# Moving rotary key sums, a first scaling and the first row maxima between engines and places in a four-stage kernel

**Profiler page.** The page is one execution under the profiler, slowest core; times in us unless marked ns, Lnnn a source line. Parts: engine busy times, 40 slices in busy tenths (PEclk is TensorE's granted clock), DMA queues, the critical chain, the costliest instruction groups (busy, mean ns, idle before and its releaser), DMA issues.

```text
span 447.3 us, 10317 instructions
## 1 busy us (share of the span) xinstructions
PE 389.3 (87%) x4249; PEld 240.4 (54%) x4249; DVE 271.4 (61%) x575; ACT 162.7 (36%) x359; POOL 118.7 (27%) x225
## 2 busy tenths in 40 slices
PE   0588996589979999998996598999999899999896
PEld 0455563474433466546873356776676545555554
DVE  1585987638862943565569888888987613225212
ACT  1224333052324211120110357888787467121210
POOL 7855999250031211002310100221123021020000
PEclk9859999756989999999997589999999799999999
DMA  6799411120011699717867607443500000000001
GB/s 185 230 292 278 138 36 35 37 90 4 13 54 46 189 328 264 228 27 200 149 160 126 153 17 158 89 84 72 108 3 4 5 3 1 0 1 26 21 1 47
DMA packets 51154, 43.63 MB, mean 98 GB/s; under 512 B 5504, under 2 KB 49956, under 8 KB 51108
## 3 DMA queue, kind: packets, MB, share of 16 engines
q1 hardware_dynamic: 48700, 40.85, 35.2%
q0 software_dynamic: 640, 1.80, 1.3%
q10 hardware_dynamic: 1768, 0.33, 0.4%
HBM read 36.22 MB, written 6.45 MB: 95 GB/s over the span
## 4 chain that ended last, share of the span: by engine, by line
PE 65%; DVE 15%; POOL 8%; DMA 4%; issue 3%; ACT 3%; SPq 1%; DVEq 0%; POOLq 0%; ACTq 0%
PE PS L1126 7%; PE PS L1356 7%; PE PS L1235 6%; PE PS L1336 6%; PE PS L1250 5%; PE PS L1185 5%; PE PS L1075 4%; PE PS L1021 3%; DVE MX L1669 3%; PE PS L1106 3%; DMA X<-in_x_dram 3%; PE PS L1140 2%; POOL SA L552 2%; PE PS L1269 2%; POOL R L562 2%
## 5 line engine op out<-in xcount | busy, mean ns | idle before, releaser
L814 ACT ACTIVATE R<-PS 128x512 f32<-128x512 f32 x128 | 74.1, 601 | 32.4 <-PE PS L1235 30.1
L1669 DVE TENSOR_REDUCE MX<-PS 128x4 f32<-128x1024 f32 x64 | 77.2, 1219 | 11.5 <-PE PS L1185 11.0
L1235 PE MATMUL PS<-R 75*32 75x256 bf16 x768 | 40.0, 290 | 4.9 <-DMA R<-MR 4.9
L1250 PE MATMUL PS<-R 128*32 128x256 f32 x512 | 40.2, 390 | 1.0 <-ACT R L823 1.0
L527 POOL TENSOR_TENSOR RSB<-RSA,MH 128x2 f32<-128x2 f32 (+3 forms) x19 | 13.8, 728 | 88.2 <-DVE RSA L1448 50.3
L1185 PE MATMUL PS<-R 72*32 72x256 bf16 x768 | 32.9, 297 | 4.1 <-DVE MX L1669 3.8
L1805 DVE TENSOR_TENSOR R<-PS,R 128x512 f32<-128x512 f32 x16 | 11.0, 690 | 40.8 <-ACT R L861 40.8
L1126 PE MATMUL PS<-R 128*128 128x256 bf16 x288 | 33.1, 273 | 2.6 <-issue 2.0
L626 POOL TENSOR_TENSOR X<-X,R 128x256 f32<-128x256 f32 x8 | 5.8, 730 | 109.1 <-ACT R L836 109.1
L1356 PE MATMUL PS<-WG,R 128*128 128x256 f32 x128 | 31.4, 390 | 1.2 <-DVE R L1805 1.2
L1126 PEld LDWEIGHTS PS<-R 128*128 128x128 bf16 x288 | 28.0, 98 | 7.6 <-issue 3.6
(11 more groups left out here) (268 smaller groups left out, 721.2 us busy)
## 6 DMA issues: line engine op xcount, KB each, us to landing
R<-kparts_d SPq DMA_DIRECT2D x24, 192.0 KB
WG<-in_L_ffn_w_gate_up_dram SPq DMA_DIRECT2D x6, 704.0 KB, 9.5
R<-in_L_ffn_w_gate_up_dram SPq DMA_DIRECT2D x6, 704.0 KB, 12.8
R<-qparts_d SPq DMA_DIRECT2D x18, 192.0 KB
WD<-in_L_ffn_w_down_dram SPq DMA_DIRECT2D x6, 352.0 KB
R<-in_L_ffn_w_down_dram SPq DMA_DIRECT2D x6, 352.0 KB
R<-kpad_d SPq DMA_DIRECT2D x1, 2048.0 KB, 9.0
kparts_d<-SA SPq DMA_DIRECT2D x4, 384.0 KB, 2.8
```

What stands on the lines that cost most here:

```text
L814: act.activation(PX[:, G % 4, H % 2].rearrange("p m n -> p (m n)"), PS[:, H % 2, :], ACT.Exp, scale=sc).then_inc(p_ok, 1)
L1235: last = pe.matmul(PS[32 * j:32 * j + 32, H % 2, m * L:m * L + L], KST[b % NPLACE][0:SROWS, h, k0:k0 + 32], QST[b % NPLACE][0:SROWS, h, :] ...
L1250: last = pe.matmul(PS[32 * j:32 * j + 32, 6, 0:L], V32[:, b % 2, m, 4 * q + j, :], PX[:, (2 * Q + j // 2) % 4, j % 2, m, :], start=(m == 0 ...
L1669: dve.tensor_reduce(MX[:, 2 * (M % UN):2 * (M % UN) + 2, :].rearrange("p h m -> p (h m)"), PS[:, bk:bk + 2, :].rearrange("p a n -> p (a n) ...
```

**Timings so far.**

| what | us |
|---|---|
| time, median of three | 447.45 (447.26 to 450.12) |
| profiled execution's own time, and its span | 448.99, 447.3 |
| busy: PE, VectorE, ScalarE, GpSimd | 389.3, 271.4, 162.7, 118.7 |
| chain that ended last: PE, VectorE, GpSimd, DMA | 65%, 15%, 8%, 4% of the span |
| one row maximum (L1669, 64 of them) | 1.219 |
| last sum of a convolution head on VectorE, start and length | 82.30, 1.23 |
| scaling of two blocks on ScalarE (L721) | 1.10 |

**Reference program.**

```python
x = x + tanh(g_xattn[0]) * conv_attention(ctx, ctx, layernorm(x))      # 16 heads, long convolution
x = x + tanh(g_ffn[0])   * moe(layernorm(x))                           # 32 experts, top 6, capacity 48, and a shared expert
x = x + tanh(g_xattn[1]) * rotary_attention(layernorm(x), ctx, ctx)    # 16 heads of 8, softmax over 256
x = x + tanh(g_ffn[1])   * lowrank_moe(x)                              # 8 experts, top 2, rank 128
...
# rotary_attention, keys and queries alike:
k = Wk @ key + bk
k = k * freqs[0] + rotate_half(k) * freqs[1]
scores = einsum('bdhn,bdhm->bhnm', q, k) / sqrt(8)
prob = softmax(scores, axis=-1)
```

**Patch.** The rotary sums of two of the four key pairs go from GpSimd to VectorE (`keysum`), and their matmuls to other heads (`KEYS`). The first layer norm's scaling goes from VectorE to ScalarE. The last tile's product of the expert loop gets a PSUM bank of its own (`y_bank`), and parts of the combining are placed around it. The first eight of the ten early row maxima are placed between the last two batches' combining matmuls, and the queries' turning and its banks are moved accordingly. The loads of the last block's weights are issued later.

```diff
-        QBANK = (6, 4, 0)
+        QBANK = (6, 0, 0)
+        KEYS = (1, 4, 8, 12)
+        def y_bank(k):
+            return 7 if k == KT0 - 1 else 5
+        def smax_bank(M):
+            return 4 if M % 2 == 0 else 6 if M < UN else 2
...
             sp.wait_ge(y_pe, KT0)
-            sp.dma_start(WA, wa.rearrange("e (k p) r -> p e k r", p=P)).then_inc(ld_ab, 16)
-            sp.dma_start(WB, wb.rearrange("e p n -> p e n")).then_inc(ld_ab, 16)
...
             stack(3, "q")
+            sp.dma_start(WA, wa.rearrange("e (k p) r -> p e k r", p=P)).then_inc(ld_ab, 16)
             for b in range(B):
...
+                if b == 1:
+                    sp.dma_start(WB, wb.rearrange("e p n -> p e n")).then_inc(ld_ab, 16)
...
             kv_head(0)
-            root(0, B)
+            root(0, B, True)
             for h in range(1, NH):
                 kv_head(h)
-                if h >= 5 and h % 3 == 2:
-                    kmul(h // 3 - 1)
-                if h >= 6 and h % 3 == 0:
-                    kpart(h // 3 - 2, 0)
-                if h >= 7 and h % 3 == 1:
-                    kpart(h // 3 - 2, 1)
+                if h == 8:
+                    kmul(1)
+                if h in (5, 9, 13):
+                    kpart(h // 4 - 1, 0)
+                if h in (6, 10, 14):
+                    kpart(h // 4 - 1, 1)
+            kmul(QC - 1)
+            kpart(QC - 1, 0)
             kpart(QC - 1, 1)
...
+            act.wait_ge(ln_pow, 1)
+            for b in range(B):
+                ins = act.activation(XN[:, b, :], X[:, b, :], ACT.Identity, bias=NB[:, b:b + 1], scale=RS[:, b:b + 1])
+                if b % HB == HB - 1:
+                    ins.then_inc(ln_ok, 1)
...
-                if 1 <= h and h % 3 == 1 and h // 3 < QC:
-                    rope_mm(h // 3, 0, CTX, kp_pe, kp_free, 6)
+                if h in KEYS:
+                    rope_mm(KEYS.index(h), 0, CTX, kp_pe, kp_free, 6)
...
+                if k == KT0 - 1:
+                    first_pair([k - 2])
                 at_turn(k)
...
-                if k >= 8:
+                if 8 <= k < KT0 - 1:
                     first_pair([k - 2])
+            for k in range(2):
+                combine(k, 2)
+            down(KT0 - 1)
             first_pair([KT0 - 2])
-            down(KT0 - 1)
+            for k in range(2, 6):
+                combine(k, 2)
...
             first_pair([KT0 - 1]).then_inc(mo_pe, 1)
-            for b in range(2, B):
+            for k in range(6, KT0):
+                combine(k, 2)
+            pe.wait_ge(ln_ok, LN3 + 1)
+            rope_mm(0, 2, XN, qp_pe, None, QBANK[0])
+            for b in range(3, B - 2):
                 for k in range(KT0):
                     last = combine(k, b)
                 if b % 2 == 1:
                     last.then_inc(mo_pe, 1)
-                if b in (3, 5):
-                    pe.wait_ge(ln_ok, LN3 + b // 2)
-                    rope_mm(b // 2 - 1, 2, XN, qp_pe, None, QBANK[b // 2 - 1])
+            pe.wait_ge(ln_ok, LN3 + 2)
+            pe.wait_ge(mo_x, 2)
+            rope_mm(1, 2, XN, qp_pe, None, QBANK[1])
+            for M in range(UN):
+                smax(early.pop(0))
+                for k in range(3 * M, 3 * M + 3):
+                    last = combine(k % KT0, B - 2 + k // KT0)
+                if M == 4:
+                    pe.wait_ge(ln_ok, LN3 + QC - 1)
+                    rope_mm(2, 2, XN, qp_pe, qp_free, QBANK[2])
+            last.then_inc(mo_pe, 1)
+            smax(early.pop(0))
+            maxturn(0)
             while early:
                 smax(early.pop(0))
-                if early and early[0] == 2:
-                    pe.wait_ge(ln_ok, LN3 + QC - 1)
-                    rope_mm(QC - 2, 2, XN, qp_pe, None, QBANK[QC - 2])
-                if early and early[0] == UN + 1:
-                    maxturn(0)
...
-            stats(range(B))
-            apply(range(HB))
-            apply(range(HB, B), 0)
+            stats(range(B), True)
...
+            def keysum(c):
+                dve.wait_ge(kp_free, c + 1)
+                for t, f in (("a", 0), ("b", 1)):
+                    v = two(KR[t])
+                    ins = dve.tensor_tensor(v, v, bc(FQ[:, f, :], [P, 2, L], 1), ALU.mult)
+                done(ins)
+                dve.tensor_tensor(KR["a"], KR["a"], KR["b"], ALU.add).then_inc(k_sum, 1)
             for h in range(NH):
                 zmul(h)
+                if h == 1:
+                    keysum(0)
+                if h == 9:
+                    keysum(2)
...
+            first, second, third = (qrope(c) for c in range(QC - 1))
+            first.pop(0)()
+            first.pop(0)()
+            moved(1)
+            first.pop(0)()
+            apply(range(2, 4))
+            first.pop(0)()
+            moved(2)
+            second.pop(0)()
+            second.pop(0)()
+            apply(range(4, 6))
+            rowmax(0)
+            second.pop(0)()
+            rowmax(1)
+            second.pop(0)()
+            for M in range(2, 6):
+                rowmax(M)
+            third.pop(0)()
+            for M in range(6, UN):
+                rowmax(M)
+            maxparts(0)
             moved(QC - 1)
-            for M in range(EARLY):
+            maxcopy(0)
+            while third:
+                third.pop(0)()
+            for M in range(UN, EARLY):
                 rowmax(M)
```

More of the change, by code:

```diff
@@ L1101, in down @@
                 pe.wait_ge(at_ok, k + 1)
-                if k >= 1:
+                if 1 <= k < KT0 - 1:
                     pe.wait_ge(y_ok, k)
@@ L1105, in product @@
                     jj = e % 4
-                    return pe.matmul(PS[32 * jj:32 * jj + 32, 5, 0:L], lhsT[:, 32 * jj:32 * jj + 32],
+                    return pe.matmul(PS[32 * jj:32 * jj + 32, y_bank(k), 0:L], lhsT[:, 32 * jj:32 * jj + 32],
                                      downw(e // 2)[:, e % 2, f, :], start=first, stop=final, skip_group_check=True)
@@ L1165, in _ @@
                     first_pair(range(3, 6))
-                if k >= 8:
+                if 8 <= k < KT0 - 1:
                     first_pair([k - 2])
+            for k in range(2):
+                combine(k, 2)
+            down(KT0 - 1)
             first_pair([KT0 - 2])
-            down(KT0 - 1)
+            for k in range(2, 6):
+                combine(k, 2)
             def smax(M):
                 b, g = divmod(M, UN)
-                if M == 0:
-                    pe.wait_ge(qp_free, 2)
                 if M == 1:
+                    pe.wait_ge(qp_free, 1)
+                if M == UN + 1:
                     pe.wait_ge(mo_x, QC)
@@ L1184, in smax @@
                             q0 = m * P + 32 * j
-                            last = pe.matmul(PS[32 * j:32 * j + 32, 4 - 2 * (M % 2) + hh, m * L:m * L + L],
+                            last = pe.matmul(PS[32 * j:32 * j + 32, smax_bank(M) + hh, m * L:m * L + L],
                                              QST[b % NPLACE][0:NT, 2 * g + hh, q0:q0 + 32],
@@ L1449, in stats, with apply @@
                     .then_inc(ln_var, 1)
-            def apply(bs, step=1):
-                lk[0] += step
+            def apply(bs):
+                lk[0] += 1
                 dve.wait_ge(ln_pow, lk[0])
@@ L1539, in _ @@
                 stats(range(2 * g, 2 * g + 2), True)
-            lk[0] += QC
+            lk[0] += 1 + QC
             dve.wait_ge(bv_pe, 1)
@@ L1637, in yout @@
                     dve.wait_ge(y_ok, k)
-                yp, y = PS[:, 5, 0:L], yparts(k)
+                yp, y = PS[:, y_bank(k), 0:L], yparts(k)
                 done(dve.tensor_scalar(y[:, 0, :], yp, WS[:, k:k + 1], None, ALU.mult))
@@ L1667, in rowmax @@
                 dve.wait_ge(s_pe, M + 1)
-                bk = 4 - 2 * (M % 2)
+                bk = smax_bank(M)
                 dve.tensor_reduce(MX[:, 2 * (M % UN):2 * (M % UN) + 2, :].rearrange("p h m -> p (h m)"),
```

**Predicted.** The prediction took GpSimd's chain of waits to bound the kernel up to about 83 us, with VectorE becoming the bound after the change. It summed 447.4 - 6 + 1.3 - 2 to about 440.7, and predicted 440.5 us, range 435 to 446.

**Outcome.** The kernel now needs 2.6% more time.

The changed kernel takes 460.65 us (median of four, 458.06 to 465.03) against 447.36 for the kernel before. The ratio is 1.026, with a 95% interval of 1.019 to 1.034: 2.6% slower, where 1.5% faster was forecast. The kernel before scattered on the chips that ran the experiments (445.7 to 464.2 us).

What follows compares the result with a forecast made beforehand.

Steps and rivals of the forecast that it cites:

- the first stretch: Up to about 83 us: GpSimd's chain of waits gives way to VectorE as the bound, saving 6 us, all on the path.
- The tail of the expert loop: At the loop's last wait: PE is filled there, and the first combining sum ends about 1.4 us earlier.
- second stretch: After the first stretch, to the scores: row maxima overlap the last combining; scores begin near 250.6 us; 1.3 us added.
- the end of the last combining: After the expert loop: it moves to near 241 us from 232.8, and SyncE issues eight key-row transfers only after it.
- 3.2 us from the issue of the maxima's rows to the first score: Before the scores: the maxima's rows, starting near 247.4 us, need 3.2 us until the first score.
- some 2 us back afterwards: After the scores begin: VectorE's smaller backlog gives some 2 us back.
- The case against: Woven loop: late first query rows and the eight transfers return the whole 6 us, giving 447 us; no chance of its own.

**Why the prediction was wrong.**

**The main cause.** The changed kernel is 2.6% slower because of the order of PE's (TensorE's) work after the expert loop. The change put work that could run behind waits that it doesn't need: the fourth batch's combining behind the layer norm of the first pair of batches (4.8 us idle), and the last two batches' combining behind the first row maxima, whose query rows came through DRAM only at 230.1 us (7.1 us idle). The last combining ended at 246.8 us instead of 232.8. Eight transfers of key rows wait for it, and the rows of the maxima, without which no score can start, stand behind these in SyncE's queue. The stretch from the first added pair of batches to the first scores grew from 43.5 to 61.8 us. With only those two orders on PE put back it took 46.0 us, and the kernel 0.995 times the time before (445.45 us, 0.990 to 0.9995); with the whole order of the stretch put back, 42.7 us and 0.983 times (441.64 us). VectorE's order has a share, too: the changed kernel with the last two turning steps of the first queries put ahead of the second pair's addition won 7.0 us of the stretch (54.8 instead of 61.8) and ran in 1.009 times the time before. But with PE's two orders right, the changed VectorE order costs no more than the 2.5 to 3.3 us that remain.

**Right: the first stretch, a little short.** The forecast said that GpSimd bounds the convolution, that VectorE takes over as the bound at 2.52 us a head, and that this gives 6 us. The last head ended 4.9 us earlier (78.59 instead of 83.53), and the heads ran at 2.51 us. The forecast had counted an end at 77.3: the second key sum on VectorE, beside a busy GpSimd, took 3.6 us instead of 2.1, and the heads waited another 1.5 us, most of it for PE; but they also began 1.6 us earlier than counted. The tail of the expert loop gave 0.9 us, not the 1.4 forecast. That the first pair was added 7.5 us earlier, about the 7.4 that the two add up to, is luck: 1.7 us of it came from PE's clock ahead of the loop, and not from the change. With the whole second stretch put back the kernel ran in 0.983 times the time before (0.976 to 0.990).

**Wrong: the end of the last combining.** The prediction did see that the last combining moves behind the early row maxima and that SyncE's key rows hang on it. It put the end near 241 us, counted without the 6 us of the first stretch, so at 235 in the changed kernel; it came at 246.8, 11.8 us later. The prediction took for granted when the loop starts in which the combining and the row maxima alternate. It left out that PE would stand for that layer norm with nothing ahead of it (4.8 us, then 3.6 us instead of 1.7 for the query matmuls at half clock). The first queries' last turning steps, behind a pair's addition that waits for the combining thus delayed, then let the query rows leave at 219.2 us, and these need 10.8 us more through DRAM until the first row maximum. The scores, forecast for 244.6 us (250.6 less 6), began at 260.1: of these 15.5 us, 12.0 were lost before the maxima's rows left.

**Wrong: 3.2 us from the issue of the maxima's rows to the first score.** This was taken from a trace in which the maxima's rows had an empty queue ahead of them. Behind the eight key transfers it took 6.7 us (253.41 to 260.12), which is the other 3.5 us. These rows of the tile of the maxima, of the kernel before and of the one after, show the transfer itself:

```profile
DMA to landing us min/median/max: 1.8/1.8/1.9
```

```profile
DMA to landing us min/median/max: 4.9/5.0/5.0
```

The Trainium skill, page "DMA: Bandwidth & Descriptors", section "Queues, rings and completion order", says that each DMA engine takes the descriptors of one ring in order; the 5.0 us beside 1.8 agree. Sending the maxima's rows ahead of the key rows, as the only edit, brought the scores to 251.7 us, and yet the kernel took 1.022 times the time before (459.86 us), not clearly less than the 1.026 without that edit: the second batch's maxima then stood behind the delayed transfers and a weight load of the changed kernel, and PE lost 4.6 us there and worked another 7.8 us at half clock.

**Wrong: some 2 us back afterwards, from a smaller backlog of VectorE.** From the first scores to the end it took 197.9 us, and 198.0 before. Two row maxima fewer in VectorE's list at that point bought nothing.

**The case against.** The prediction's own strongest case against it named the right mechanism, late query rows and eight transfers behind them, but priced it at the 6 us of the first stretch. It was worth 18.3, because PE's two waits, the DRAM trip and the queue stand one after another.

**Open.** Of the 18.3 us some 2.5 remain with the two orders put back. In that run the phase from the first row maximum's matmul to the copied maxima takes 16.7 us (225.28 to 241.95), and 13.4 before (232.68 to 246.05); four turning steps of the queries, 2.8 us of VectorE, stand between its row maxima, and VectorE waits 2.6 us there (0.9 before) for PE, whose third pair of query matmuls took 3.5 us at a clock of 0.54 instead of 1.9. That these two are the rest was read, not tried.

**What to carry to other kernels.**

Filling an engine that waits for another is only a gain if the filler's own inputs are there: in an in-order engine, put what can run ahead of each wait, and place a product of a long trip (here 9 to 11 us through DRAM) behind work that covers it. Before moving the last piece of a stage, look for every queue that waits for it, and for what stands behind that wait in the same queue. A latency read from a trace holds for the queue as it stood there.

**What the hardware showed that was not expected.**

In these traces a tensor-tensor operation of VectorE with both inputs in SBUF and GpSimd slow each other down. The first key sum's products, with GpSimd idle, took 0.65 us each (1.29 for two); the second's, with GpSimd at work, 1.09, and its addition 1.41 instead of 0.69. GpSimd's own products in that stretch, on its timeline of the kernel after:

```profile
58.87 0.61 POOL L573 TENSOR_TENSOR R<-R 128x256 f32<-128x256 f32 x1
...
60.44 1.06 POOL L573 TENSOR_TENSOR R<-R 128x256 f32<-128x256 f32 x1
61.47 1.48 POOL L570 TENSOR_TENSOR R<-R 128x512 f32<-128x512 f32 x1
```

They grew from 0.61 to 1.06 and from 1.04 to 1.48 us, while VectorE's products that read PSUM and SBUF took 0.68 to 0.69 us throughout. The Trainium skill, page "GPSIMD Engine Reference", lists in its specifications that GpSimd shares its SBUF interfaces with VectorE and contends with instructions of two SBUF inputs; these rows agree, and give the price: 1.6 us on a key sum of 2.0 (1.1 to 1.4 in the traces of the six experiments).
